# Storing attention words as two packed f16 parts, turned by TensorE and masked by one VectorE instruction, in 24 block combinations instead of 18

## The diff under test

The two f16 parts of an exponential now lie side by side in one 32-bit word. For a computed pair ScalarE writes the scaled exponential and its high part, VectorE writes the low part, and then VectorE masks the whole word with one minimum against the scaled mask byte, both read as f32, into a ring of words (`W`), from which `weigh` reads either part with a stride of two. Kept pairs store such words, unmasked. A turned pair is transposed by TensorE into PSUM, and one VectorE instruction masks it from there straight into `W`; ScalarE does nothing for it, and there is no splitting.

`KEPT` grows from 18 to 24 combinations (36 to 48 turned pairs of 128). Some places lie where the next mask load must first wait for the first turned pairs of the block before. A fourth mask is loaded again in the second phase. The lag grows from 3 to 4 pairs, and rings change their size. The rows of x for the residual come by DMA in every block instead of only the late ones, and behind all four mask pieces. The work on the finished block before starts at a pair that depends on the block (`sums_at`). Rows within a block are permuted when the mask is cast, so that the transposed columns are contiguous. The diff is cut to its core.

```diff
-    LAG = 3
-    RING = 4
+    LAG = 4
+    RING = 5
+    ES = 3
...
-    KEPT = {(0, 1): (4, 0), (1, 2): (4, 0), (0, 2): (4, 1), (0, 3): (5, 0), (1, 3): (5, 1), (1, 4): (6, 0), (2, 4): (6, 1),
-            (2, 3): (0, 0), (2, 5): (0, 1), (3, 4): (0, 0), (3, 5): (1, 0), (3, 6): (1, 1), (4, 5): (0, 0), (4, 6): (2, 0),
-            (4, 7): (2, 1), (5, 6): (0, 1), (5, 7): (0, 0), (6, 7): (1, 0)}
-    AGAIN = (0, 1, 2)
-    SECOND = (3, 4, 5, 6, 7, 0, 1, 2)
+    assert D == P
+    KEPT = {(0, 1): (6, 0), (0, 2): (4, 0), (0, 3): (4, 1), (0, 4): (5, 0), (0, 5): (6, 1), (1, 2): (6, 0), (1, 3): (0, 0),
+            (1, 4): (5, 1), (1, 5): (7, 1), (1, 6): (0, 1), (2, 3): (6, 0), (2, 4): (1, 0), (2, 5): (7, 0), (2, 7): (1, 1),
+            (3, 4): (6, 0), (3, 5): (0, 0), (3, 6): (2, 1), (3, 7): (2, 0), (4, 5): (1, 0), (4, 6): (3, 0), (4, 7): (3, 1),
+            (5, 6): (0, 0), (5, 7): (1, 0), (6, 7): (0, 0)}
+    AGAIN = (0, 1, 2, 3)
+    SECOND = (4, 5, 6, 7, 0, 1, 2, 3)
...
+    def sums_at(b):
+        first = [m for m in range(NP) if turned(b, m)][0]
+        return max(LAG, min(8, first + 3))
...
-        E = sb("E", [P, RING, 2, BI], F32)
-        eh = sb("eh", [P, RING, 2, BI], F16)
-        el = sb("el", [P, RING, 2, BI], F16)
+        E = sb("E", [P, ES, 2, BI], F32)
+        W = sb("W", [P, RING, 2, BI], F32)
...
-        def unmasked(b, m):
-            return kept_rows(b, m // 2)[:, m % 2, :, :] if kept(b, m) else E[:, m % RING, :, :]
-        def turned_view(t):
-            return t.rearrange("p u (f q) -> p u f q", q=P)
-        def turned_mask(b, m):
-            return adjT[:, b, m, :].bitcast(U8).rearrange("p (u q f) -> p u f q", u=2, f=4)
-        def weigh_cols(t, b, m, a, i_tile):
-            if turned(b, m):
-                part = i_tile % 2 * 2 + a
-                return t[:, m % RING, i_tile // 2, part * P:(part + 1) * P]
-            return t[:, m % RING, a, i_tile // 2 * HB + i_tile % 2:(i_tile // 2 + 1) * HB:2]
-        def adj_cols(r, j, cols):
-            return adjT[:, r, j // 2, :].bitcast(F8).rearrange("p (i a) -> p a i", a=2)[:, j % 2, cols]
+        def at(t):
+            return slice((t % 2 * 2 + t // 2) * P, (t % 2 * 2 + t // 2 + 1) * P)
+        def words(b, m):
+            return kept_rows(b, m // 2)[:, m % 2, :, :] if kept(b, m) else W[:, (b * NP + m) % RING, :, :]
+        def parts(b, m):
+            return words(b, m).bitcast(F16).rearrange("p a (i h) -> p h a i", h=2)
+        def weigh_cols(part, n, a, t):
+            return W[:, n % RING, a, at(t)].bitcast(F16).rearrange("p (i h) -> p h i", h=2)[:, part, :]
...
-                sp.wait_ge(chain, 5 * b - 2)
+                if later(b):
+                    sp.wait_ge(chain, 5 * b - 2)
                 sp.dma_start(rows_in_twos(xres[:, :, :]), x_v[b]).then_inc(xres_in, 16)
             load_mask(1)
+            load_xres(0)
             for b in range(1, NB):
                 if b + 1 < NB:
-                    load_mask(b + 1, range(MP // 2))
-                if b >= XB:
-                    load_xres(b)
-                if b + 1 < NB:
-                    load_mask(b + 1, range(MP // 2, MP))
+                    load_mask(b + 1)
+                load_xres(b)
                 store_x1(b - 1)
...
+                ne = computed[n]
                 act.wait_ge(s_filled, n + 1)
-                if turned(b, m):
-                    act.wait_ge(lo_done, n - RING + 1)
-                    nc.scalar.activation(E[:, m % RING, :, :], S[m % 2], ACT.Copy, scale=EPRE).then_inc(e_done, 1)
-                    return
-                act.wait_ge(scaled, (computed[n] + 1) * small + 1)
+                act.wait_ge(scaled, (ne + 1) * small + 1)
+                if ne >= ES:
+                    act.wait_ge(lo_done, ne - ES + 1)
+                nc.scalar.activation(E[:, ne % ES, :, :], S[m % 2], ACT.Exp,
+                                     bias=col(C_BB), scale=col(C_BS)).then_inc(e_done, 1)
+            def split_hi(b, m):
+                n = b * NP + m
+                ne = computed[n]
+                act.wait_ge(e_done, ne + 1)
                 if kept(b, m):
                     slot, half = KEPT[b, m // 2]
                     if slot == NB - 2:
                         act.wait_ge(uT_filled, UG)
-                    if slot in AGAIN:
-                        act.wait_ge(masked, (slot + 1) * NP)
+                    if slot == NB - 1:
+                        act.wait_ge(x_lo, len(XPART))
+                    if slot in AGAIN and slot < b:
+                        act.wait_ge(masked, computed[(slot + 1) * NP])
+                        if slot:
+                            act.wait_ge(turned_masked, (slot + 1) * NP - computed[(slot + 1) * NP])
                     for done in sorted(pairs_turned(slot, half, b))[-1:]:
                         act.wait_ge(s_filled, done)
-                elif later(b) or m >= RING:
-                    act.wait_ge(lo_done, n - RING + 1)
-                nc.scalar.activation(unmasked(b, m), S[m % 2], ACT.Exp,
-                                     bias=col(C_BB), scale=col(C_BS)).then_inc(e_done, 1)
-            def split_hi(b, m):
-                n = b * NP + m
-                act.wait_ge(masked, n + 1)
-                if later(b) or m >= RING:
+                elif n >= RING:
                     act.wait_ge(pv_done, n - RING + 1)
-                nc.scalar.activation(eh[:, m % RING, :, :], E[:, m % RING, :, :], ACT.Copy,
-                                     scale=ECAST).then_inc(hi_done, 1)
+                nc.scalar.activation(parts(b, m)[:, 1, :, :], E[:, ne % ES, :, :], ACT.Copy, scale=ESC).then_inc(hi_done, 1)
...
+            split_hi(0, NP - 1)
             for b in range(1, NB):
                 for m in range(NP):
                     if m == LAG:
                         read_out(b - 1)
-                    exp_pair(b, m)
-                    split_hi(*((b, m - 1) if m else (b - 1, NP - 1)))
-                    if m in (11, 12, 13):
-                        normalise(b - 1, {11: [0, 1], 12: [2], 13: [3]}[m])
-                    if m == 14:
+                    if not turned(b, m):
+                        exp_pair(b, m)
+                        split_hi(b, m)
+                    step = m - sums_at(b)
+                    if step == 5:
+                        normalise(b - 1, range(0, IT if last_block(b) else HT))
+                    if step == (5 if last_block(b) else 6):
+                        if not last_block(b):
+                            normalise(b - 1, range(HT, IT))
                         split_x1_hi(b - 1)
-            split_hi(NB - 1, NP - 1)
...
-                e = E[:, m % RING, :, :]
-                if kept(b, m) and n >= RING:
-                    dve.wait_ge(lo_done, n - RING + 1)
                 if turned(b, m):
-                    nc.vector.tensor_tensor(turned_view(e), turned_view(e), turned_mask(b, m),
-                                            ALU.min).then_inc(masked, 1)
+                    dve.wait_ge(s_filled, n + 1)
+                    words_in = S[m % 2]
                 else:
-                    nc.vector.scalar_tensor_tensor(out=e, in0=unmasked(b, m), scalar=EPRE, in1=mask_bytes(b, m),
-                                                   op0=ALU.mult, op1=ALU.min).then_inc(masked, 1)
+                    dve.wait_ge(lo_done, computed[n] + 1)
+                    words_in = words(b, m)
+                if n >= RING and (turned(b, m) or kept(b, m)):
+                    dve.wait_ge(pv_done, n - RING + 1)
+                nc.vector.scalar_tensor_tensor(out=W[:, n % RING, :, :], in0=mask_bytes(b, m), scalar=MSC, in1=words_in,
+                                               op0=ALU.mult, op1=ALU.min).then_inc(turned_masked if turned(b, m) else masked, 1)
             def split_lo(b, m):
-                n = b * NP + m
-                dve.wait_ge(hi_done, n + 1)
-                s = m % RING
-                nc.vector.scalar_tensor_tensor(out=el[:, s, :, :], in0=E[:, s, :, :], scalar=ECAST, in1=eh[:, s, :, :],
-                                               op0=ALU.mult, op1=ALU.subtract).then_inc(lo_done, 1)
+                ne = computed[b * NP + m]
+                dve.wait_ge(hi_done, ne + 1)
+                hi_lo = parts(b, m)
+                nc.vector.scalar_tensor_tensor(out=hi_lo[:, 0, :, :], in0=E[:, ne % ES, :, :], scalar=ESC,
+                                               in1=hi_lo[:, 1, :, :], op0=ALU.mult, op1=ALU.subtract).then_inc(lo_done, 1)
+            def computed_pair(n):
+                return n >= 0 and not turned(*divmod(n, NP))
+            def low_and_mask(n):
+                now = n < NPAIR and not computed_pair(n)
+                if now:
+                    if computed_pair(n - 1) and computed_pair(n - 2):
+                        mask_pair(*divmod(n - 2, NP))
+                    mask_pair(*divmod(n, NP))
+                if n <= NPAIR and computed_pair(n - 1):
+                    split_lo(*divmod(n - 1, NP))
```

(142 more changed lines are left out.)

44 lines of the change are left out of this document (18 added, 26 removed).

## The computation

```
def _L0_gnn_ref(x, adj, beta):
    norm2 = jnp.linalg.norm(x, axis=1, keepdims=True)
    cos = beta[0] * (x @ x.T) / (norm2 @ norm2.T + 1e-07)
    masked = cos + (1.0 - adj) * -1000000000.0
    P = jax.nn.softmax(masked, axis=1)
    return P @ x
def _L1_gnn_ref(x, edge_index, weight):
    support = jnp.matmul(x, weight)
    return jnp.matmul(edge_index, support)
x = _layernorm(x + _L0_gnn_ref(x, adj, L0_gnn_beta), axis=-1)
x = _layernorm(x + _L1_gnn_ref(x, adj, L1_gnn_weight), axis=-1)
```

## Where the time went without the edit

| what | value |
|---|---|
| device time, median of 3 runs | 477.42 us (475.84 to 479.45) |
| profiled execution, its own time | 476.56 us |
| profiled execution, its span | 474.8 us |
| granted TensorE clock, mean | 0.999 |
| TensorE (PE) busy | 460.4 us, 97% of the span |
| VectorE (DVE) busy | 380.4 us, 80% |
| ScalarE (ACT) busy | 316.0 us, 67% |
| GpSimd (POOL) busy | 60.7 us, 13% |
| DMA, mean over the span | 53.36 MB, 112 GB/s |

### Profiler output for the unedited kernel

The page is one execution under the profiler, slowest core; times in us unless marked ns, Lnnn a source line. Parts: engine busy times, 40 slices in busy tenths (PEclk is TensorE's granted clock), DMA queues, the critical chain, the costliest instruction groups (busy, mean ns, idle before and its releaser), DMA issues.

```text
span 474.8 us, 9013 instructions
## 1 busy us (share of the span) xinstructions
PE 460.4 (97%) x3623; PEld 321.2 (68%) x3623; DVE 380.4 (80%) x600; ACT 316.0 (67%) x375; POOL 60.7 (13%) x75
## 2 busy tenths in 40 slices
PE   7889999999999999999999999999999999999995
PEld 7556776687679667966786778668864444444484
DVE  4899999999999999999999999999973033321363
ACT  5989988898799899979979898998952000000000
POOL 5811010210210120111102002000100000000011
PEclk9999999999999999999999999999999999999999
DMA  8999999999999999999999997950053819931102
GB/s 201 96 108 122 117 115 105 99 124 121 143 135 98 154 144 95 164 112 104 161 107 129 136 128 116 97 124 23 2 187 93 165 39 204 170 76 46 44 23 67
DMA packets 126508, 53.36 MB, mean 112 GB/s; under 512 B 94336, under 2 KB 123904, under 8 KB 126464
## 3 DMA queue, kind: packets, MB, share of 16 engines
q0 software_dynamic: 20064, 16.78, 43.3%
q1 hardware_dynamic: 106112, 35.92, 39.2%
q10 hardware_dynamic: 288, 0.07, 0.1%
HBM read 73.99 MB, written 22.81 MB: 204 GB/s over the span
## 4 chain that ended last, share of the span: by engine, by line
PE 63%; DVE 14%; DMA 14%; issue 3%; POOL 3%; ACT 1%; POOLq 0%; SPq 0%; DVEq 0%; ACTq 0%
PE psum L1148 23%; PE psum L1086 14%; DMA adj_bytes<-in_adj 7%; PE psum L1090 7%; DVE el L800 7%; DMA adjT<-adj_bytes 5%; PE psum L1066 5%; PE psum L1064 5%; PE psum L1065 5%; DVE E L789 3%; PE psum L1054 3%; DVE E L792 2%; POOL rn L448 2%; POOL adjT L454 1%; ACT E L543 1%
## 5 line engine op out<-in xcount | busy, mean ns | idle before, releaser
L1086 PE MATMUL psum<-xaug,eh 128*128 128x257 f16 x1024 | 185.0, 274 | 3.8 <-DVE uT L665 1.6
L1090 PE MATMUL psum<-xaug,el 128*128 128x129 f16 x1024 | 175.7, 221 | 0.0
L800 DVE SCALAR_TENSOR_TENSOR el<-E,eh 128x1024 f16<-128x1024 f32 x128 | 155.6, 1216 | 0.0
L552 ACT ACTIVATE eh<-E 128x1024 f16<-128x1024 f32 x128 | 134.9, 1054 | 11.0 <-DVE E L789 6.0
L1086 PEld LDWEIGHTS psum<-xaug,eh 128*128 128x128 f16 x1024 | 99.5, 98 | 31.7 <-DVE el L800 10.7
L1148 PE MATMUL psum<-adjT,uT 128*128 128x512 fp8e4 (+1 forms) x576 | 112.3, 355 | 0.4 <-DMA uT<-x_parts 0.4
L1090 PEld LDWEIGHTS psum<-xaug,el 128*128 128x128 f16 x1024 | 100.4, 98 | 8.8
L1148 PEld LDWEIGHTS psum<-adjT,uT 128*128 128x128 f16 x576 | 56.0, 98 | 53.3 <-issue 0.6
L543 ACT ACTIVATE E<-psum,sc 128x1024 f32<-128x1024 f32 x56 | 67.5, 1205 | 12.6 <-PE psum L1066 12.2
L792 DVE SCALAR_TENSOR_TENSOR E<-E,adjT 128x1024 f32<-128x1024 f32 x56 | 68.3, 1220 | 3.3 <-ACT E L543 3.1
L1064 PE MATMUL psum<-uT 128*128 128x512 f16 x184 | 69.8, 379 | 0.0
(11 more groups left out here) (89 smaller groups left out, 300.4 us busy)
## 6 DMA issues: line engine op xcount, KB each, us to landing
adj_bytes<-in_adj POOLq DMA_DIRECT2D x27, 512.0 KB, 11.6
adj_bytes<-in_adj POOLq DMA_DIRECT2D x9, 256.0 KB, 7.1
x_rows<-x SPq DMA_DIRECT2D x8, 256.0 KB, 2.8
E<-x_rows SPq DMA_DIRECT2D x8, 256.0 KB, 3.1
out<-E SPq DMA_DIRECT2D x16, 128.0 KB, 2.2
x_parts<-x1p SPq DMA_DIRECT2D x7, 256.0 KB, 4.3
adjT<-in_x SPq DMA_DIRECT2D x3, 512.0 KB, 6.8
uT<-x_parts SPq DMA_DIRECT2D x2, 512.0 KB, 5.8
```

What stands on the lines that cost most here:

```text
L552: nc.scalar.activation(eh[:, m % RING, :, :], E[:, m % RING, :, :], ACT.Copy, scale=ECAST).then_inc(hi_done, 1)
L800: nc.vector.scalar_tensor_tensor(out=el[:, s, :, :], in0=E[:, s, :, :], scalar=ECAST, in1=eh[:, s, :, :], op0=ALU.mult, op1=ALU.subtract). ...
L1086: return nc.tensor.matmul(O[t][:, 0:XC], weigh_cols(eh, b, m, a, t), xaug[:, j, :], start=start, stop=stop)
L1090: return nc.tensor.matmul(O[t][:, 0:D + 1], weigh_cols(el, b, m, a, t), xaug[:, j, 0:D + 1], start=False, stop=False)
```

## On the chip

Run time went down by 0.74%.

The changed kernel takes 473.39 us in the median (471.02 to 477.58, 20 runs) against 476.61 us for the kernel before; the ratio is 0.9926, with a 95% interval of 0.9906 to 0.9946. So it is faster, by 0.7%, where 469.5 us had been forecast.

A forecast was written before the change was run, and what follows sets the result against it. TensorE was taken to carry the time, with VectorE level in the late blocks. Terms of -3.4 (work), -5.4 (waits) and +1.3 (lag) summed to -7.5, about 469.5 us, between 463 and 476.

The forecast's parts named there:

- TensorE would shed 3.4 us by twelve more turned pairs: TensorE's work: 36 turned pairs become 48, and twelve pairs at 0.28 us each save 3.4 us.
- VectorE's wait would fall away in the last four blocks: Last four blocks: TensorE's waiting for VectorE ends, 42.49 - 40.4 in the first, about 1.1 in each other, 5.4 us together.
- VectorE and ScalarE were off the path: VectorE sheds about 58 us and ScalarE more, nearly all off the path, worth only what VectorE made TensorE wait.
- the early blocks have nothing to give: Early blocks: they already run at TensorE's rate and give nothing more.
- The longer lag: First weighing: it comes one pair later, costing about 1.3 us, while TensorE waits on ramp-up anyway.
- The strongest way to the other side: Residual's rows load behind four mask pieces; VectorE stalls TensorE 2 to 3 us in six blocks, near 484 us; slower: 0.10.

## Looking back

### Why the prediction was wrong

A computed pair is one whose scores TensorE forms; for it ScalarE writes the high f16 parts (the high pass) and VectorE the low ones (the low pass). A turned pair is transposed from kept words and needs neither. A wait is what a block of rows takes beyond the time that TensorE's own work needs at the spacings of its pairs.

The main cause of the small gain: the changed kernel writes the two f16 parts with a stride of two. ScalarE's high pass went from 1.05 us to between 1.36 and 1.41, and VectorE's low pass from 1.22 to between 1.33 and 1.38, and that makes TensorE wait for them. With nothing changed but the parts written one after the other (the words are then not the reference's), the kernel took 467.8 us instead of 473.39, and the waits in the third to eighth blocks fell from 5.3 us to 0.3.

The forecast was 3.4 us less work for TensorE, 5.4 us less waiting and 1.3 us more for the longer lag, 7.5 us in sum. The traces show 9.7 us less work, 4.0 us more waiting and 1.2 us more for the rest behind the last scores. That 473.39 us came out as near to the forecast as it did is in part luck: the first two terms were off by 6.3 and 9.4 us in opposite directions. (From the 477.42 us on record before, 7.5 us less is 469.9 and not 469.5, a slip without effect.)

- That TensorE would shed 3.4 us by twelve more turned pairs was too little. A turned pair's spacing also fell from 2.35 to 2.22 us, since its 128 words now lie side by side: with the transposes reading every other word the spacing was 2.35 us again and the kernel took 476.37 us. For 48 turned pairs that is 6.2 us more, and over the second to eighth blocks TensorE's own work fell by 9.7 us. This term was sized too small by two thirds.
- That VectorE's wait would fall away in the last four blocks, for a gain of 5.4 us, is the step that failed. First, the wait was 3.3 us there, not 5.4: the first of these blocks had been measured by a window that did not begin at a block's start, and the 42.49 us taken for it are 41.09 when cut at its first scores (0.6 us of wait, not 2.1), and in the last block the wait was 0.5 us, not 1.1. Second, the waits of the second to eighth blocks did not fall but rose from 4.0 to 8.0 us. The prediction counted passes and multiplied by the old durations; it did not ask what the new layout does to a pass that writes it. VectorE's busy time fell by 44 us where 58 had been counted, and 10 of the missing 14 are the 80 low passes that grew. With the parts one after the other and the residual's first rows loaded earlier, the waits did fall away, to 0.2 us in the seven blocks.
- That VectorE and ScalarE were off the path once their busy sums fell was the reasoning behind it, and it does not hold by stretches. In a run of computed pairs ScalarE needs 2.48 us a pair where TensorE needs 2.635. In the fourth block it falls behind when it normalises the block before, then gains back 0.15 us a pair, and begins the exponential of the block's last pair 0.27 us after the fifth block has started. With the parts one after the other it needed 2.2 us and began it 1.0 us before that start.
- That the early blocks have nothing to give was right, but they had something to lose: the second block went from 42.15 to 44.00 us. It has 14 computed pairs, so it has most of the longer passes; and VectorE waited for the residual's rows.
- The longer lag (four pairs instead of three between a pair's scores and its weighing) was put at 1.3 us in the first block. The cost came at the end: the rest after the last scores went from 129.78 to 130.94 us with one more pair to weigh. With the 18 combinations of before, and so without the fourth mask loaded again, it was 130.9 us too, so that load is not the reason. The first block took 45.11 us against 45.18, although TensorE's granted clock stood at 0.50 (1.2 GHz, the lower of its two levels) for 3.4 us of it, from 28.1 us on, after TensorE had been busy for 1.2 of the 4.1 us ahead of that; before the change it stayed at 1.00 there.
- The strongest way to the other side was the residual's rows, loaded in every block behind the four DMA pieces of the next mask and late in each, which was to end near 484 us. They were late in the second block alone, by 0.9 us. With their first load issued ahead of the mask pieces the block took 43.04 us instead of 44.00. With the parts one after the other this wait stands out more: VectorE then waited 3.6 us for the same rows, and only with both mended did the block take 41.50 us and the kernel 464.59.
- That the loss does not come from the number of turned pairs: with the 36 turned pairs of before in an otherwise changed kernel it took 480.99 us, 4.3 more than the kernel before beside it. The further twelve pairs then earn 7.6 us.
- That VectorE masks a block's first turned pair behind two pairs of the block before was the rival explanation. With the first turned mask moved ahead of the second of these the kernel took 473.02 us, no different; the stall of about 0.8 us moved from the block's third turned pair to its fourth.

### What to carry to other kernels

When data are packed so that one later instruction can do the work of two, look at what the packing does to the instructions that write it: here a stride of two lengthened one pass by a third and another by a tenth. Engines that have much slack on average may have almost none in a stretch, and a pass that leaves 0.15 us a pair to catch up is felt at the next hand-over; compare periods per item in each stretch, not busy sums. Cut windows where a block really begins, or the wait that is to be won is mis-sized.

### What the runs showed of the hardware

- Writing f16 values into every other place, 4 bytes apart, took ScalarE 1.41 us for 1024 values a partition where one after the other took 1.06, and VectorE (which here also reads an f16 operand so) 1.33 where it took 1.22. The Trainium skill, on the page "SBUF — State Buffer", in the section on the DMA port swizzle, says that accesses share 16-byte lines and that strides up to 8 bf16 values (as wide as f16) are free. For these writes the runs do not agree, and the measurement decides.
- A weight load of 128 x 128 f32 values for a transpose took 141 ns in the mean with 128 neighbours and 208 ns with every other value, and the pair 2.22 instead of 2.35 us. The same section counts strides up to 4 fp32 values as free; here, again, a stride of two was not. The f16 weight loads of the weighing, which in the changed kernel read every other value in all pairs and in the kernel before in the computed ones alone, took 98 ns in the mean in both.
